# A fused mask-and-minimum on VectorE, output copies moved to VectorE, and statistics of pairs 2 to 7 taken later

### What is the reference?

```python
h = concat([patches(x) @ W_tok, txt_w[x_txt]], axis=1)       # 16 x 164 x 256
n = layernorm(h)
q_lat, c_kv = latents(n)                                     # 16 heads
attn = einsum('bqhd..,bkl->bhqk', q_lat, c_kv) / sqrt(16)
attn = softmax(where(causal, attn, -inf))
h = h + y(attn, c_kv)
xn = layernorm(layernorm(h)) * gamma + beta
abel = gelu(xn @ abel_w + abel_b)
top2, weights = top_k(xn @ gate_w + gate_b, 2)
moe = sum(weights * expert(xn)) ; moe = moe @ expm(g0) @ expm(g1) @ expm(g2)
g = sigmoid(concat([abel, moe]) @ gc_w + gc_b)
h = h + abel * (1 - g) + moe * g
```

### What was edited?

VectorE's `mask` takes the place of `shift`. The scores come without a mask and negated (the weights are scaled by -0.25), and twelve fused operations per round add the mask and give the row minimum, one for each head and item and one for each head's patches. ScalarE's exponential applies the sign and takes the minimum as its bias, in twelve operations. VectorE and no longer ScalarE copies the attention outputs out (`y_out`), in the last round of a middle pair after `pick_experts`. Of the first normalizations, pair 1's statistics stay ahead of the rounds, those of pairs 2 to 7 go into rounds of pairs 0 and 1, as do the routing tables. TensorE's embeddings 6 and 7 go into the first round.

```diff
 # TensorE
-                    after(pe, s_shifted, n)
-                    for i in range(4):
-                        pe.matmul(ps[:, i, ...], identb[:], maskb[...], start=True, stop=False, ...)
-                        pe.matmul(ps[0:PROWS, i, ...], identb[:, 0:PROWS], maskp[...], ...)
+                    after(pe, s_masked, 3 * n)
...
                         if at == 0:
+                            embed(6)
+                            embed(7)
...
-            embed(6)
-            embed(7)
-            pe.wait_ge(s_ld_attn, 48)
-            pe.wait_ge(s_emb_ev, PAIRS)
+            pe.wait_ge(s_ld_attn, 16)
+            pe.wait_ge(s_emb_ev, 6)
 # ScalarE
             def probs(n, rp):
-                act.wait_ge(s_shifted, n + 1)
-                act.activation(two(Pt[rp], 0, STEP, NQ), two(Pt[rp], 0, STEP, NQ), ACT.Exp, scale=0.25)
-                act.activation(two(Pp[rp][0:PROWS], 0, 64, NPATCH), ..., ACT.Exp, scale=0.25).then_inc(s_probs, 1)
+                for b in range(2):
+                    act.wait_ge(s_masked, 3 * n + b + 1)
+                    for i in range(4):
+                        r = Pt[rp][:, i, STEP * b:STEP * b + NQ]
+                        last = act.activation(r, r, ACT.Exp, scale=-1.0, bias=low[rp][:, b, i:i + 1])
+                    last.then_inc(s_probs, 1)
+                act.wait_ge(s_masked, 3 * n + 3)
+                for i in range(4):
+                    r = Pp[rp][0:PROWS, i, :].rearrange("p (g n) -> p g n", g=2)[:, :, 0:NPATCH]
+                    last = act.activation(r, r, ACT.Exp, scale=-1.0, bias=lowp[rp][:, i:i + 1])
+                last.then_inc(s_probs, 1)
-            def y_out(q, b, p, g):
-                act.wait_ge(s_pv, q + 1)
-                copy(yTs[p][:, g, b * NQ:(b + 1) * NQ], ps[:, 4 + b, 0:NQ]).then_inc(s_yt, 1)
 # VectorE
-            def shift(n, rp):
-                dve.wait_ge(s_scores, n + 1)
-                dve.tensor_reduce(mx[:], st, AX, ALU.max)
-                step(dve.tensor_reduce(mxp[:], sp_, mybir.AxisListType.XY, ALU.max))
-                dve.tensor_tensor(two(Pt[rp], 0, STEP, NQ), st, mx[:]..., ALU.subtract)
-                dve.tensor_tensor(two(Pp[rp][0:PROWS], 0, 64, NPATCH), sp_, mxp[:]..., ALU.subtract).then_inc(s_shifted, 1)
+            def mask(n, rp):
+                dve.wait_ge(s_scores, n + 1)
+                dve.memset(carry[:, 0:1], 0.0)
+                for b in range(2):
+                    hidden = maskt[:, NPATCH:NPATCH + NQ] if b == 0 else maskt[:, 0:NQ]
+                    for i in range(4):
+                        at = slice(STEP * b, STEP * b + NQ)
+                        last = dve.tensor_tensor_reduce(Pt[rp][:, i, at], ps[:, i, at], hidden, 1.0, 3e38, ALU.add, ALU.min,
+                                                        low[rp][:, b, i:i + 1])
+                    last.then_inc(s_masked, 1)
+                for i in range(4):
+                    last = dve.tensor_tensor_reduce(
+                        Pp[rp][0:PROWS, i, :]..., ps[0:PROWS, i, PP:PP + 128]..., maskp[:]...,
+                        1.0, 3e38, ALU.add, ALU.min, lowp[rp][:, i:i + 1])
+                last.then_inc(s_masked, 1)
+            def y_out(q, p, g):
+                for b in range(2):
+                    dve.wait_ge(s_pv, q + 1 + b)
+                    dve.tensor_copy(yTs[p][:, g, b * NQ:(b + 1) * NQ], ps[:, 4 + b, 0:NQ]).then_inc(s_yt, 1)
...
-            dve.wait_ge(s_gath, 16 * (NB - 2))
-            for j in range(1, PAIRS):
-                dve.wait_ge(s_emb_ev, j + 1)
-                last = statistics(...)
-            refine(s_ln1_rs, 1, rstd1, 3, TILES)
+            dve.wait_ge(s_gath1, 32)
+            pair_statistics(1).then_inc(s_ln1_var, 1)
+            refine(s_ln1_rs, 1, rstd1, 3, 6)
...
             def round_(j, k, par, at):
-                shift(n, k % 2)
+                mask(n, k % 2)
+                if k == 3 and at > 1:
+                    pick_experts(e, par)
+                if k or at:
+                    y_out(q, of, g)
...
                 if at == 0:
+                    if k == 0:
+                        rest_statistics((2, 3))
                     if k == 2:
+                        refine(s_ln1_rs, 2, rstd1, 6, 12)
                         generators_scale()
+                if at == 1:
+                    if k == 0:
+                        rest_statistics((4, 5))
+                    if k == 2:
+                        rest_statistics((6, 7))
+                    if k == 3:
+                        refine(s_ln1_rs, 3, rstd1, 12, TILES)
+                        routing_tables()
```

More of the change, by code:

```diff
@@ L54 @@
 EARLY_SQUARINGS = 2
+EMBED_BANK = (0, 1, 2, 3, 0, 1, 4, 5)
 class Chain:
@@ L92, in early_fusion_program @@
         ident = sb("ident", [128, 128])
-        identb = sb("identb", [128, 128], BF16)
         maskb = sb("maskb", [128, 2 * NQ + 2 * NPATCH], BF16)
-        maskp = sb("maskp", [128, PROWS], BF16)
+        maskb2 = sb("maskb2", [PROWS, PROWS], BF16)
+        maskt = sb("maskt", [128, NPATCH + NQ])
+        maskp = sb("maskp", [PROWS, PROWS])
         gam = sb("gam", [128, D])
@@ L214, in early_fusion_program @@
         carry = sb("carry", [128, 2])
-        mx = sb("mx", [128, 4, 2])
-        mxp = sb("mxp", [PROWS, 4])
+        low = [sb(f"low{k}", [128, 2, 4]) for k in range(2)]
+        lowp = [sb(f"lowp{k}", [PROWS, 4]) for k in range(2)]
         rec = sb("rec", [128, 3, HEADS])
@@ L277, in early_fusion_program @@
         s_gath0 = sem("gath0")
+        s_gath1 = sem("gath1")
         s_gath = sem("gath")
@@ L290, in early_fusion_program @@
         s_ln1_rs = sem("ln1_rs")
+        s_ln1_all = sem("ln1_all")
         s_x_ready = sem("x_ready")
@@ L303, in early_fusion_program @@
         s_scores = sem("scores")
-        s_shifted = sem("shifted")
+        s_masked = sem("masked")
         s_probs = sem("probs")
@@ L445, in _ @@
             load_patches(2)
-            for dst, name in ((identb[:], "identb"), (maskb[:], "maskb")):
-                sp.dma_start(dst, ins[name]).then_inc(s_ld_attn, 16)
+            sp.dma_start(maskb[:], ins["maskb"]).then_inc(s_ld_mask, 16)
             sp.wait_ge(s_ones_set, 1)
@@ L450, in _ @@
                 at = slice(NPATCH * b, NPATCH * (b + 1))
-                sp.dma_start(maskp[at, at], ins["maskb"][0:NPATCH, 2 * NQ:2 * NQ + NPATCH]).then_inc(s_ld_mask, 16)
+                sp.dma_start(maskb2[at, at], ins["maskb"][0:NPATCH, 2 * NQ:2 * NQ + NPATCH]).then_inc(s_ld_mask, 16)
             sp.dma_start(wag, ins["ag"].rearrange("(c p) n -> p c n", p=128)).then_inc(s_ld_attn, 16)
@@ L467, in _ @@
             sp.wait_ge(s_blank, 4)
-            sp.wait_ge(s_gath, 16 * (NB - 2))
+            sp.wait_ge(s_gath, 16 * (NB - 4))
             fill(0)
@@ L560, in _ @@
                     in_offset=bass.IndirectOffsetOnAxis(ap=ids[:, b:b + 1], axis=0),
-                ).then_inc(s_gath0 if b < 2 else s_gath, 16)
+                ).then_inc((s_gath0, s_gath1)[b // 2] if b < 4 else s_gath, 16)
             pool.memset(pre_all[:].rearrange("p (c u) n -> p c u n", u=3)[:, :, 2, :], 0.0).then_inc(s_ag_ev, 1)
@@ L628, in _ @@
             pool.partition_all_reduce(rows[:, 7:8], rows[:, 6:7], 128, RMAX).then_inc(s_norm_all, 1)
+            pool.wait_ge(s_ln1_all, 1)
             first_norm(2)
@@ L631, in _ @@
             finish_rows(0)
+            pool.wait_ge(s_ln1_all, 2)
             first_norm(4)
@@ L676, in embed @@
                     pe.wait_ge(s_ld_patches[j // 2 - 1], 16)
-                acc(ps[0:PROWS, j % 4, 0:D],
+                acc(ps[0:PROWS, EMBED_BANK[j], 0:D],
                     [(patches[:, c, j * PROWS:(j + 1) * PROWS], wtok[:, c, :]) for c in range(FC)]).then_inc(s_emb_mm, 1)
@@ L744, in score @@
                     pe.matmul(ps[:, i, STEP * b:STEP * b + NQ], qT[p][r, g // 2, b * SECOND:b * SECOND + NTXT],
-                              keys[r, g // 2, b * NQ:(b + 1) * NQ], start=False, stop=True, skip_group_check=True)
+                              keys[r, g // 2, b * NQ:(b + 1) * NQ], start=True, stop=True, skip_group_check=True)
                 if b == 1:
@@ L753, in score, with turn_texts @@
                             keys[r, g // 2, patches_of].rearrange("p (g n) -> p g n", g=2),
-                            start=False, stop=True, skip_group_check=True)
+                            start=True, stop=True, skip_group_check=True)
                     last.then_inc(s_scores, 1)
-            def turn_texts(b, rp):
+            def turn_texts(b, rp, n):
+                pe.wait_ge(s_probs, 3 * n - 2 + b)
                 for i in range(4):
@@ L762, in turn_texts, with turn_patches @@
                 last.then_inc(s_p_tr, 1)
-            def turn_patches(half, rp):
+            def turn_patches(half, rp, n):
+                if half == 0:
+                    pe.wait_ge(s_probs, 3 * n)
                 for m in range(2):
@@ L935, in after_values @@
                 if k == 0 and at == 0:
-                    pe.wait_ge(s_q_cp, 1)
```

(107 more changed lines are left out.)

### Where does the old version spend its time?

One profiled execution on the slowest core, in us unless ns is written; L12 is line 12 of the kernel. 1 busy time (PEld: TensorE's weight loads), 2 busy tenths in 40 slices (PEclk: granted clock), 3 DMA queues, 4 the chain that ended last, 5 costly groups with the idle time before them and its releaser, 6 DMA issues.

```text
span 620.7 us, 15483 instructions
## 1 busy us (share of the span) xinstructions
PE 557.0 (90%) x4905; PEld 451.3 (73%) x4906; DVE 385.9 (62%) x1105; ACT 293.2 (47%) x724; POOL 205.6 (33%) x210
## 2 busy tenths in 40 slices
PE   6959999998989998999989999999999999996593
PEld 3646676766666666767767788999999999995472
DVE  7396778596868879595798754344333344444185
ACT  1226666464646646464551222655555555554120
POOL 6500405033425363331276450122222222222540
PEclk9978999999999999999989999999999999999697
DMA  8899999101001010100001161576777766662942
GB/s 267 226 336 350 349 349 338 58 2 44 7 9 37 0 46 1 48 2 19 29 2 47 57 246 45 162 224 213 210 211 211 206 214 224 216 206 80 280 139 99
DMA packets 67383, 90.16 MB, mean 145 GB/s; under 512 B 6001, under 2 KB 48465, under 8 KB 67217
## 3 DMA queue, kind: packets, MB, share of 16 engines
q1 hardware_dynamic: 61968, 75.54, 39.9%
q0 software_dynamic: 5376, 14.11, 6.7%
HBM read 51.40 MB, written 38.22 MB: 144 GB/s over the span
## 4 chain that ended last, share of the span: by engine, by line
issue 30%; PE 26%; DVE 20%; POOL 11%; ACT 8%; DMA 4%; SPq 1%; DVEq 0%; POOLq 0%
POOL eod L650 7%; PE ps L669 7%; PE ps L842 7%; ACT arena L1186 6%; DVE stats L1477 2%; POOL h_all L558 2%; PE ps L797 2%; DVE mx L1514 2%; PE ps L790 1%; PE ps L783 1%; DVE ysum L1528 1%; DMA out<-arena 1%; DMA h_all<-in_txt_w,ids 1%; DVE arena L1554 1%; DVE arena L1912 1%
## 5 line engine op out<-in xcount | busy, mean ns | idle before, releaser
L1186 ACT ACTIVATE arena<-ps 128x512 f32<-128x512 f32 (+4 forms) x313 | 137.8, 495 | 166.7 <-PE ps L760 31.6
L650 POOL DMA_INDIRECT eod<-arena,backi x48 | 46.5, 968 | 156.1 <-DVE arena L1845 155.8
L1107 PE MATMUL ps<-arena 128*128 128x128 f32 x768 | 93.7, 275 | 0.7 <-ACT arena L1186 0.7
L1116 PE MATMUL ps<-arena 128*128 x384 | 91.0, 379 | 0.0
L1107 PEld LDWEIGHTS ps<-arena 128*128 128x128 f32 x768 | 89.5, 192 | 1.0 <-ACT arena L1186 1.0
L1395 ACT ACTIVATE arena<-ps,eb1T 128x128 f32<-128x128 f32 x192 | 54.9, 369 | 64.8 <-PE ps L1107 64.7
L1845 DVE SCALAR_TENSOR_TENSOR arena<-ps,share,eb2w 128x256 f32<-128x256 f32 x48 | 23.2, 484 | 85.9 <-PE ps L1116 59.5
L1116 PEld LDWEIGHTS ps<-arena 128*128 128x128 f32 x384 | 69.1, 190 | 8.0
L592 POOL DMA_INDIRECT xg<-xrow,slots x48 | 47.1, 982 | 72.3 <-DVE slots L1600 59.7
L669 PE MATMUL ps<-arena 128*72 128x256 f32 (+5 forms) x240 | 62.2, 404 | 0.4 <-DMA arena<-in_uq_pad 0.4
L842 PE MATMUL ps<-arena 128*128 128x256 f32 x256 | 61.3, 389 | 0.6 <-DVE pre_all L1566 0.6
(11 more groups left out here) (202 smaller groups left out, 927.9 us busy)
## 6 DMA issues: line engine op xcount, KB each, us to landing
arena<-in_ew SPq DMA_DIRECT2D x56, 512.0 KB, 3.7
xg<-blank SPq DMA_DIRECT2D x21, 1088.0 KB, 13.3
arena<-xg SPq DMA_DIRECT2D x48, 136.0 KB, 2.9
arena<-eod SPq DMA_DIRECT2D x8, 512.0 KB
out<-arena SPq DMA_DIRECT2D x16, 128.0 KB
arena<-in_patches SPq DMA_DIRECT2D x3, 432.0 KB, 9.4
arena<-eod SPq DMA_DIRECT2D x8, 144.0 KB
arena<-in_eb SPq DMA_DIRECT2D x1, 1024.0 KB, 9.9
```

What stands on the lines that cost most here:

```text
L650: pool.indirect_dma_start(out=eod, out_offset=bass.IndirectOffsetOnAxis(ap=backi[:, t:t + 1], axis=0), in_=eo[t % 2], in_offset=None).then ...
L1107: last = pe.matmul(ps[:, 1 + p, m * 128:(m + 1) * 128], w1[p][:, k, m * 128:(m + 1) * 128], tokT[p][:, k, :], start=(k == 0), stop=(k == 1))
L1116: last = pe.matmul(ps[:, 4 + p, 0:D], hidT[p][:, k, :], w, start=(k == 0), stop=(k == 3))
L1186: return act.activation(o, i_, ACT.Copy)
```

### What were the times without the change?

| What | Value |
| --- | --- |
| Median of three runs | 620.47 us |
| The profiled execution: its own time, its span | 622.58 us, 620.7 us |
| TensorE busy in the span | 557.0 us (90%) |
| VectorE busy in the span | 385.9 us (62%) |
| ScalarE busy in the span | 293.2 us (47%) |
| GpSimd busy in the span | 205.6 us (33%) |
| 145 to 180 us, of 35 us: TensorE, VectorE, ScalarE busy | 31.30, 28.29, 19.19 us |
| Granted clock of TensorE, 145 to 180 us | 1.00 of full speed |

### What did the forecast say?

It took the start to be bound by VectorE, with TensorE waiting for VectorE in the middle pairs. The terms -10 (start) +3 (deferred statistics) -2 (shorter rounds) +2.5 (copies) gave -6.5 us: 614.0 us, range 605 to 621.

### What happened to the run time?

The edit cost 1.8% of the run time.

| What | Before | After |
| --- | --- | --- |
| Median, us (4 runs each) | 620.69 | 631.76 |
| Ratio after to before, 95% interval | | 1.0182 (1.0146 to 1.0219) |
| Profiled execution: span, us | 620.7 | 629.6 |
| ScalarE busy, us | 293.2 | 341.3 |
| VectorE busy, us | 385.9 | 375.3 |

The kernel became slower by 1.8%; one of its four runs, 641.68 us, was a slow one and is left out of the ratio. The last four lines tell where. The turn of the normalized rows is TensorE's transposition of them, in the first round of the pair after next. The start is 9.6 us earlier, 5 of these are gone when the third pair begins, and from there to the turn behind the last round the changed kernel needs 233.4 us where the kernel before needed 220.5. Little happens behind the rounds.

The account below looks back on a forecast made before the run.

Parts of the forecast that it names:

- The start, 10 us earlier: At the start, with one pair's statistics left there, the second round begins about 10 us earlier, on the path to the end.
- the deferred statistics: Six deferred pairs on VectorE, about 1.66 us each; most fit into its waits, the last two delay pair 1 by about 3 us.
- shorter rounds: Shorter rounds in pairs 0 and 1 give about 2 us back.
- VectorE's fused mask, 2.8 us if neighbours overlap: In middle pairs, a round's twelve fused operations on VectorE take 2.8 us if neighbours overlap; passes over the scores last about 3.8.
- The 3.5 us without overlap: VectorE's fused operations on eight of 164 and four of 72 columns, at about 1 ns an element, take 3.5 us.
- it gains little: In middle pairs VectorE gains little, at 2.8 or 3.5 us plus 0.55 for output copies against about 3.8.
- The copies behind the picking, 0.4 us lost per pair: Last round of a pair: outputs copied after picking delay TensorE's turn and VectorE's row copy; 0.4 us six times, 2.5 us.
- ScalarE's exponentials, which cost nothing: ScalarE's twelve exponentials in place of two start before all masks are done and cost nothing.
- The strongest way to the slower side: Fused operations without overlap, 3.7 us or more, copies holding TensorE 2 us per middle pair: 12 lost against 7, 626 us.

### Why was the prediction wrong?

The main cause of the measured loss is that the change fills two lists at once: ScalarE's by twelve narrow exponentials a round (3.76 us where two wide ones took 1.73), and VectorE's by the copies of the attention outputs, which stand there behind the picking of experts. The first holds TensorE in the middle pairs, the second there and in the last pair. The prediction put the first at nothing and the second at 2.5 us in all; these are the steps that failed. With the copies back on ScalarE and two exponentials without the row minimum (other probabilities, the same sizes), and the rest of the change kept, the kernel took 611.6 us, against 631.8 with both costs: 20 us. Undoing one alone does not help, since the other then sets the pace: with the copies back on ScalarE beside the twelve exponentials it took 651.7 us, with two exponentials and the copies still behind the picking 635.8. Swapping copies and picking alone gave 630.2, and with two exponentials as well 618.4.

Point by point:

- The start, 10 us earlier: right in size (9.6 us at the second round's scores), but what becomes of it hangs on the rest. The prediction let the deferred statistics cost 3 us in pair 1 and shorter rounds give 2 back. With the later statistics alone the kernel took 620.4 us against 618.8 for the kernel before beside it: the gain was 7.5 us in the second round and nothing one round into the third pair. The last two pairs' statistics held TensorE 3.20 us, and the granted clock then stayed at 0.50 until 107 us. The prediction priced the delay rightly and left out the slow stretch behind it. In the whole change 4.6 us were left at the third pair's first turn of normalized rows, and 8.7 in the run of 611.6 us.
- VectorE's fused mask, 2.8 us if neighbours overlap: right, 2.7 us measured in the middle pairs and 3.0 in the first round. (The 3.5 us without overlap hold about 0.16 us an operation that the prediction left unsaid: 1 ns an element alone gives 1.6 us.) That it gains little was too low: the run that kept it without the other costs took about 9 us less than the one with the later statistics alone, and its undisturbed middle pairs were 1.0 to 1.6 us shorter than before. The prediction had no term for that.
- The copies behind the picking, 0.4 us lost per pair: this step failed. TensorE stood 1.75 to 1.97 us before its transposition (the turn) of the normalized rows in four of five middle pairs and 6.34 behind the last round, 14.5 us in six places. The prediction followed only VectorE, from the mask to its copy of the rows, and counted how much later that copy comes. What counts as well is that TensorE, which has lost its mask matmuls and comes sooner, stands still meanwhile and, in three of the six places, works at half clock then. In the last pair the picking itself took 8.4 us (322.69 to 331.12) and not some 4, while GpSimd ran additions; the same slowness was there before, from 319.22 to 327.07, but nobody waited for it.
- ScalarE's exponentials, which cost nothing because they start before all masks are done: wrong. In the pair from 213 to 247 us they do so in two of four rounds (at 226.12, with masks until 227.26), and in the other two the masks are done before ScalarE gets to them (at 243.96, with masks until 243.30). In every round they last 2 us longer, and ScalarE's copies of the next pair's keys stand behind them. TensorE's wait for these, ahead of the values' matmuls, grew from 5.4 to 11.9 us. The profile before showed ScalarE busy for only 19 of 35 us; that share hides that its work in a round is a chain. With the copies ahead of the picking, two exponentials in place of twelve made the kernel 10 to 12 us faster.
- The strongest way to the slower side was near: it named copies that hold TensorE for 2 us in each middle pair. But it tied them to fused operations that don't overlap, and those overlapped; it had no word of the exponentials.

Two pages of the Trainium skill bear on this. "ScalarE: Activation LUTs" (section "What ACT_TABLE_LOAD costs") states that an operation whose bias is a pointer to one value per partition takes about 280 ns and 0.833 ns an element, some 93 ns more than with an immediate bias, and that neighbours overlap by about 93 ns. An estimate from that page is 417 ns for 164 columns and 3.7 us for the twelve; the trace has 435 ns in the mean, and 3.76 us. "TensorE: Matmul & The Clock Gate" (section "What's actually happening") says that the clock has two states only and that recent work decides which. The traces agree on the two states, with granted clocks of 1.00 and 0.50 and mixtures only in windows in which it changes.

What stays open: how much of the 20 us is idle time and how much the half clock behind it. No run separates them, as each idle time brings its own stretch or none. In the change the stretches at 0.50 add up to about 27 us in the rounds, in the run with both costs undone to 14, as in the kernel before. The turn of six tiles took 1.35 us at half clock and 0.73 to 0.79 at full, less than twice as long, so an estimate from these figures puts at most half of the 13 us between them, some 7 of the 20 us, on the clock. No run has the fused mask without the later statistics either, so what each gains alone beside the other is not known.

### What carries over to other kernels?

An operation that saves one engine a pass may hand another engine many narrow ones: price the receiver's whole list, not its busy share, and look at what stands behind the new work in that list. A transfer between engines wants a place in the list where nothing long stands ahead of it and nobody waits for what stands behind. Where two costs hold the same engine, undoing one can show nothing or even a loss; undo them singly and together. And a gain at the start is to be read behind the last place where the deferred work comes due.

### What did the runs show that was not expected?

VectorE stood still once in the loop over the middle pairs. The timelines of the kernels with the fused mask show, where that loop starts its second turn, an idle time on VectorE that no other engine ended; here the changed kernel, and below it the run with copies on ScalarE and two exponentials:

```profile
175.50 0.84 DVE L1572 COPY arena<-ps 128x656 f32<-128x656 f32 x1 [2.66 <-issue]
```

```profile
170.04 0.84 DVE L1569 COPY arena<-ps 128x656 f32<-128x656 f32 x1 [3.14 <-issue]
...
171.13 1.92 PE L759 MATMUL ps<-ident,arena 128*128 128x128 f32 x8 [3.80 <-DVE arena L1569]
```

It was 2.5 to 3.1 us in five of the six runs with the fused mask (the change among them), and in neither kernel with the old one. VectorE has 1852 instructions in the changed kernel and 1105 before, and one instruction queue in the profile's table moved 25 packets instead of 15 (the other 22 instead of 24). Whether the fetching of instructions causes it was not tried. In the run of 611.6 us TensorE waited 3.80 us behind it, and that pair took 38.3 us where its neighbours took 34.

VectorE's small operations were very slow in the last pair while GpSimd ran additions: a cast of 128x6 took 2.32 us, where it takes 0.17 in a middle pair. No run moved those additions, so that they cause it is not shown.
